# A four-layer graph network on one core: an order of its own for the first five periods, and a later filter

### What is the reference?

```python
def reference(x, adj, ...):                       # x, adj: (64, 128, 128)
    # layer 0: tanh scores, masked softmax by adj, weighted sum of h = x @ W
    x = _layernorm(x + _L0_gnn_ref(x, adj, W0, a0))
    # layer 1: leaky-relu scores, softmax, plus adj @ h, leaky relu
    x = _layernorm(x + _L1_gnn_ref(x, adj, W1, a1))
    # layer 2: for every pair (i, j): leaky_relu(g_r[i] + g_l[j]), 8 heads of 16,
    #          dotted with w_attn, masked softmax over j, weighted sum of g_r
    x = _layernorm(x + _L2_gnn_ref(x, adj, W_l, W_r, w_attn))
    # layer 3: radial filter of the "distances" adj (0 or 1) through
    #          ssp(f @ fw1 + fb1) @ fw2 + fb2, messages, ssp(agg @ ow1 + ob1) @ ow2 + ob2
    x = _layernorm(x + _L3_gnn_ref(x, adj, ...))
    return x
```

### What was edited?

Five periods written out, and the filter two periods later.

The five first periods (`u` = -1 to 4, where the first only turns graph 0) get a written-out list on each engine, `first_periods()`; the general list starts at `u = 5`. One-time work of the fourth layer moves to later periods (`filter_exponents` from 1 to 2; `filter_radial`, `filter_hidden`, `filter_bias`, `filter_softplus`, `output_row` and `output_row_kept` from 2 to 3; `filter_values`, `filter_scaled`, `out1_matrices` and `out1_kept` from 3 to 4), and stands at other places among the calls. SyncE issues the inputs of graphs 0 to 3 each ahead of a layer's weights, and two of the four loads for layer 0 go to ScalarE's queue. No operation is added or removed.

```diff
+FIRST = 5
...
+            def loads_early():
+                period(0)
+                load(weights0[1:2], s_w0)
+                period(1)
+                load(weights1, s_w1)
+                period(2)
+                load(weights2, s_w2)
+                period(3)
+                load(weights3, s_w3)
-            load(weights0, s_w0)
+            load(weights0[0:1], s_w0)
+            loads_early()
...
-            in_main_loop(period)
+            in_main_loop(period, 4)
...
 TensorE
             def filter_hidden(u):
-                if u != 2:
+                if u != 3:
...
             def filter_values(u):
-                if u != 3:
+                if u != 4:
...
+            def first_periods():
+                turn0(at(-1, -1))
+                columns0(0)
+                project0(at(0, 0))
+                attend0(at(0, 0))
+                turn0(at(0, -1))
+                turn_weights1(0)
+                project0(at(1, 0))
+                columns1(0)
+                turn_weights2(1)
+                turn12(1)
+                attend0(at(1, 0))
+                project12(1)
...
+                project0(at(3, 0))
+                filter_hidden(3)
+                turn12(3)
+                project12(3)
+                attend0(at(3, 0))
+                turn0(at(3, -1))
+                pair_sums(3, 4)
+                row_factors(at(3, 1))
+                output_row(3)
+                attend1(at(3, 1))
+                pair_sums(3, 5)
...
+                project12(4)
+                pair_sums(4, 0)
+                filter_values(4)
+                pair_sums(4, 1)
...
+                attend0(at(4, 0))
+                out1_matrices(4)
+                finish_scores(at(4, 4), 1)
+                attend1(at(4, 1))
+                transpose_probs(at(4, 4), 0)
...
             turn_weights0()
-            in_main_loop(period)
+            first_periods()
+            in_main_loop(period, FIRST)
...
 ScalarE
+            for to, source in weights0[2:]:
+                act.dma_start(to, source).then_inc(s_w0, 16)
             nc.scalar.preload_act_table_set("exp_and_others")
...
+            def first_periods():
...
+                copy_turned0(at(3, 0))
+                filter_radial(3)
+                copy_h0(at(3, 0))
+                relu_mix1(at(3, 2))
+                copy_turned12(3)
+                tanh_scores0(at(3, 0))
+                exp_scores0(at(3, 0))
+                copy_projected(3)
+                tiles(3, 4)
+                factors1(at(3, 1))
+                filter_softplus(3)
+                tiles(3, 5)
+                tiles(3, 6)
+                copy_nbr1(at(3, 1))
+                copy_turned0(at(4, 0))
+                tiles(3, 7)
...
 VectorE
+            def first_periods():
+                check_adj(at(0, 0))
+                recip0(at(0, 0))
+                add0(at(0, 0))
+                stats0(at(0, 0))
+                variance0(at(0, 0), 0)
+                check_adj(at(1, 0))
+                weights1_ready(0)
+                weights2_scaled(0)
+                normed_three(0)
+                score_matrices(1)
+                max1(at(1, 1), at(1, LAG))
...
+                variance1(at(2, 2), 2)
+                variance0(at(2, 0), 2)
+                filter_exponents(2)
+                recip1(at(2, 1))
+                check_adj(at(3, 0))
+                mixed1(at(2, 1))
+                normed_three(2)
+                leaky1(at(3, 2))
+                add1(at(3, 2))
+                filter_bias(3)
...
+                tiles(3, 4)
...
+                weights1(at(3, 1))
+                output_row_kept(3)
+                tiles(3, 7)
...
+                exponents1(at(4, 1))
+                filter_scaled(4)
+                tiles(4, 4)
+                tiles(4, 5)
+                out1_kept(4)
...
 GpSimd
+            def first_periods():
+                weights0(at(0, 0))
+                mask(at(3, LAG))
+                mask(at(4, LAG))
+                shifted_three(0)
...
+                weights0(at(3, 0))
+                tiles(3, 4)
+                tiles(3, 5)
+                tiles(3, 6)
+                tiles(3, 7)
+                shifted_three(3)
+                rstd_three(3)
+                tiles(4, 0)
...
```

More of the change, by code:

```diff
@@ L902, in build, with in_main_loop @@
                     (w2f[:, :], fw2), (win[:, :], w_in2f), (ow1s[:, :], ow1)]
-        def in_main_loop(period):
-            for u in range(-1, B + LAST_STAGE):
+        def in_main_loop(period, first=-1):
+            for u in range(first, B + LAST_STAGE):
                 period(u)
@@ L1201, in period @@
                 output_row(u)
+            def first_periods():
[11 more added lines that the diff above has]
+                project12(1)
+                row_factors(at(1, 1))
+                turn0(at(1, -1))
+                attend1(at(1, 1))
+                project0(at(2, 0))
+                turn12(2)
+                project12(2)
+                attend0(at(2, 0))
+                row_factors(at(2, 1))
+                attend1(at(2, 1))
+                turn0(at(2, -1))
+                project0(at(3, 0))
[9 more added lines that the diff above has]
+                pair_sums(3, 5)
+                pair_sums(3, 6)
+                pair_sums(3, 7)
+                turn12(4)
+                project0(at(4, 0))
+                finish_scores(at(4, 4), 0)
+                project12(4)
+                pair_sums(4, 0)
+                filter_values(4)
+                pair_sums(4, 1)
+                pair_sums(4, 2)
+                pair_sums(4, 3)
+                row_factors(at(4, 1))
+                attend0(at(4, 0))
[3 more added lines that the diff above has]
+                transpose_probs(at(4, 4), 0)
+                pair_sums(4, 4)
+                pair_sums(4, 5)
+                pair_sums(4, 6)
+                turn0(at(4, -1))
             turn_weights0()
-            in_main_loop(period)
+            first_periods()
+            in_main_loop(period, FIRST)
             last_phase_tensor(pe)
@@ L1387, in period @@
                 tiles(u, 7)
-            in_main_loop(period)
+            def first_periods():
+                copy_turned0(at(0, 0))
+                copy_h0(at(0, 0))
+                tanh_scores0(at(0, 0))
+                exp_scores0(at(0, 0))
+                copy_turned0(at(1, 0))
+                copy_h0(at(1, 0))
+                tanh_scores0(at(1, 0))
+                exp_scores0(at(1, 0))
+                copy_turned12(1)
+                copy_projected(1)
+                factors1(at(1, 1))
+                copy_turned0(at(2, 0))
+                copy_nbr1(at(1, 1))
+                copy_h0(at(2, 0))
+                tanh_scores0(at(2, 0))
+                relu_mix1(at(2, 2))
+                copy_turned12(2)
+                exp_scores0(at(2, 0))
+                copy_projected(2)
+                factors1(at(2, 1))
+                copy_nbr1(at(2, 1))
+                copy_turned0(at(3, 0))
[14 more added lines that the diff above has]
+                tiles(3, 7)
+                relu_mix1(at(4, 2))
+                tiles(4, 0)
+                copy_turned12(4)
+                copy_h0(at(4, 0))
+                tanh_scores0(at(4, 0))
+                tiles(4, 1)
+                copy_projected(4)
+                tiles(4, 2)
+                tiles(4, 3)
+                exp_scores0(at(4, 0))
+                factors1(at(4, 1))
+                exps(at(4, 4), 0)
+                tiles(4, 4)
+                tiles(4, 5)
+                copy_nbr1(at(4, 1))
+                tiles(4, 6)
+                exps(at(4, 4), 1)
+                copy_probs(at(4, 4), 0)
+                tiles(4, 7)
+            first_periods()
+            in_main_loop(period, FIRST)
             last_phase_scalar(act)
@@ L1466, in filter_exponents @@
             def filter_exponents(u):
-                if u != 1:
+                if u != 2:
                     return
@@ L1707, in period @@
                 leaky1(at(u, 2))
+                filter_scaled(u)
                 tiles(u, 1)
@@ L1716, in period @@
                 tiles(u, 3)
-                filter_scaled(u)
                 max1(at(u, 1), at(u, LAG))
@@ L1742, in period @@
                 mixed1(at(u, 1))
+            def first_periods():
[10 more added lines that the diff above has]
+                max1(at(1, 1), at(1, LAG))
+                recip0(at(1, 0))
+                exponents1(at(1, 1))
+                add0(at(1, 0))
+                stats0(at(1, 0))
+                weights1(at(1, 1))
+                variance0(at(1, 0), 1)
+                check_adj(at(2, 0))
+                recip1(at(1, 1))
+                mixed1(at(1, 1))
+                normed_three(1)
+                leaky1(at(2, 2))
+                add1(at(2, 2))
+                weights2_ready(1)
+                max1(at(2, 1), at(2, LAG))
+                exponents1(at(2, 1))
+                recip0(at(2, 0))
```

(77 more changed lines are left out.)

### Where does the old version spend its time?

How to read it: one execution, slowest core, us unless ns; L and a number is a source line. 1 busy time by engine, 2 the same in 40 slices (tenths; PEclk the granted TensorE clock), 3 DMA queues, 4 the chain that set the end, 5 groups by cost and what they waited for, 6 DMA issues and landing times.

```text
span 1098.7 us, 25710 instructions
## 1 busy us (share of the span) xinstructions
PE 1042.0 (95%) x8474; PEld 533.3 (49%) x8474; DVE 1014.9 (92%) x2435; ACT 1031.3 (94%) x2810; POOL 998.3 (91%) x834
## 2 busy tenths in 40 slices
PE   4599999999999999999999999999999999999794
PEld 3445545555455554555545555445554454543352
DVE  4489999999999999999999999999999999998396
ACT  2489999999999999999999999999999999999597
POOL 1399999999999999999999999999999999999475
PEclk9999999999999999999999999999999999999897
DMA  2000000000000000000000000000000000000013
GB/s 51 3 10 11 11 11 7 11 11 11 11 6 12 11 11 10 7 11 10 11 12 6 11 11 11 12 6 11 11 11 11 7 10 9 2 2 1 1 58 97
DMA packets 29807, 14.86 MB, mean 14 GB/s; under 512 B 3927, under 2 KB 29676, under 8 KB 29676
## 3 DMA queue, kind: packets, MB, share of 16 engines
q1 hardware_dynamic: 29676, 13.20, 4.2%
HBM read 9.00 MB, written 4.19 MB: 12 GB/s over the span
## 4 chain that ended last, share of the span: by engine, by line
ACT 66%; issue 17%; PE 3%; DVE 3%; POOL 1%; ACTq 0%; DVEq 0%; POOLq 0%
ACT Z L1248 17%; ACT Z L1246 12%; ACT prob L1257 11%; ACT pT L1266 5%; ACT turned L1274 3%; ACT sT L1346 2%; ACT exp L1301 2%; ACT nbr L1334 2%; ACT gl L1314 1%; ACT gx L1315 1%; ACT x12T L1282 1%; ACT tanh L1294 1%; POOL Z L1770 1%; ACT relu L1352 1%; ACT near L1359 1%
## 5 line engine op out<-in xcount | busy, mean ns | idle before, releaser
L1770 POOL TENSOR_TENSOR Z<-gl,gx 128x896 f32<-128x896 f32 x512 | 845.9, 1684 | 12.1 <-ACT gr L1316 11.5
L1531 DVE TENSOR_TENSOR Z<-bank,gx 128x1024 f32<-128x1024 f32 x512 | 608.0, 1210 | 0.0
L1248 ACT ACTIVATE Z<-Z 128x896 f32<-128x896 f32 x512 | 518.5, 1013 | 4.6 <-POOL Z L1770 4.6
L1037 PE MATMUL bank<-Z,ssum 128*32 128x512 f32 x4096 | 480.7, 597 | 2.7 <-issue 1.8
L1246 ACT ACTIVATE Z<-gl,gr 128x128 f32<-128x128 f32 x512 | 238.8, 466 | 0.0
L1037 PEld LDWEIGHTS bank<-Z,ssum 128*32 128x32 f32 x4096 | 126.0, 111 | 225.9 <-issue 186.2
L1257 ACT ACTIVATE prob<-bank,negmax 128x128 f32<-128x128 f32 x512 | 152.5, 431 | 0.0
L1048 PE MATMUL bank<-gl,slin 128*128 128x512 f32 x256 | 131.4, 595 | 0.0
L1266 ACT ACTIVATE pT<-bank 128x512 f32<-128x512 f32 x128 | 88.0, 687 | 2.0 <-PE bank L1066 2.0
L1540 DVE TENSOR_REDUCE negmax<-bank 128x4 f32<-128x512 f32 x128 | 87.2, 681 | 1.2 <-PE bank L1051 1.2
L1066 PE MATMUL bank<-ident,prob 128*128 128x128 f32 x512 | 77.5, 274 | 2.4 <-ACT prob L1257 2.3
(11 more groups left out here) (192 smaller groups left out, 1714.4 us busy)
## 6 DMA issues: line engine op xcount, KB each, us to landing
xin<-x_dram SPq DMA_DIRECT2D x64, 64.0 KB, 2.0
adj_a<-adj_dram SPq DMA_DIRECT2D x64, 64.0 KB, 1.8
out_dram<-Z SPq DMA_DIRECT2D x16, 256.0 KB, 2.3
vec<-L_gnn_w_attn_dram SPq DMA_DIRECT2D x8, 0.1 KB, 1.6
ident<-ident_dram SPq DMA_DIRECT2D x1, 64.0 KB, 2.0
w0x<-L_gnn_W_dram SPq DMA_DIRECT2D x1, 64.0 KB, 2.0
vec<-L_gnn_a_dram SPq DMA_DIRECT2D x4, 0.5 KB, 2.1
w1x<-L_gnn_W_dram SPq DMA_DIRECT2D x1, 64.0 KB, 1.9
```

The costliest lines, as they stand in the source:

```text
L1037: last = mm(E[half][32 * c:32 * c + 32, :], ssum[:, t, :], Z[:, half, t, c::4, :], start=(t == 0), stop=False, skip_group_check=True)
L1248: A(Z[:, half, t, last:TILES, :], Z[:, half, t, last:TILES, :], ACT.Relu).then_inc(s_za, 1)
L1531: V.tensor_tensor(Z[:, half, t, 0:count, :], bcast(GL[g.slot2][:, 0:N].rearrange("p (a j) -> p a j", a=1), [F, count, N]), bcast(minus_gr, ...
L1770: G.tensor_tensor(Z[:, half, t, first:TILES, :], bcast(gl[:, g.slot2:g.slot2 + 1, :], [F, TILES - first, N]), bcast(minus_gr, [F, TILES - ...
```

### How long did it take before?

| | |
|---|---|
| median of 3 runs | 1101.05 us (1100.59 to 1102.15) |
| the profiled execution, its own time | 1100.45 us |
| its span in the profile | 1098.7 us |
| TensorE (PE) busy | 1042.0 us (95%) |
| VectorE (DVE) busy | 1014.9 us (92%) |
| ScalarE (ACT) busy | 1031.3 us (94%) |
| GpSimd (POOL) busy | 998.3 us (91%) |
| chain that ended last, by engine | ACT 66%, issue 17%, PE 3%, DVE 3%, POOL 1% |

### What was expected?

It took ScalarE and GpSimd to bound the kernel once the first tile exists. Gains of 2.4, 4, 3.7 and 0.6 us sum to 10.7, less 1.7 given back: 1101.05 - 9 = 1092.0 us, range 1088.5 to 1096.0 us.

### Did it help?

The edit saved 0.78% of the run time.

The changed kernel took 1092.3 us (median of 4 runs, 1092.15 to 1093.74); the kernel before, timed beside it, took 1101.09 us. The ratio is 0.9922, with a 95% interval of 0.9907 to 0.9936. The profiled span fell from 1098.7 to 1090.4 us, by 8.3 us.

What follows compares the result with a forecast made beforehand.

Steps and rivals of the forecast that it cites:

- What bounds the kernel: After graph 0's first pair tile, ScalarE (99.38 us busy of 100) and GpSimd (97.50 us) were said to bound the kernel.
- Filter behind the first tile: Fourth layer's filter moved behind the first tile: 4 us for the second-layer output, 3.7 us for its transposed copy.
- First layer: Graph 0's reciprocal on VectorE taken at once, not behind weight work: 2.4 us counted of 3.3 us.
- Inputs ahead of small weights: In the opening loads, issuing inputs before small weights was to give about 0.6 us.
- The first tile near 36.6 us: Start of graph 0's first pair tile, forecast from a sum of 10.7 us off the old 47.26 us.
- Given back: Filter's ScalarE work, two table loads and three short steps, falling among the first tiles: 1.7 us subtracted.
- The settled pace: After the fill: the change was said to touch only the fill before the first tile.
- The filter's two terms: The 4 us for the second-layer output and 3.7 us for its transposed copy, both waits behind the filter.
- the order and the loads: In the fill: 2.4 us for graph 0's earlier reciprocal and about 0.6 us for inputs ahead of small weights.
- The forecast's way to the other side: Filter's chain among the tiles stalls TensorE, tile buffers fill, time 1104 us; chance of slower by over 0.2%: 0.02.

### Why was the prediction right?

The main cause: the first pair tile of graph 0 starts 9.8 us sooner (37.47 us instead of 47.26 us), and the engines stay nearly full behind it, so 8.3 us of the profiled span and 8.8 us of the time (1101.09 to 1092.3 us) go. Some two thirds of the earlier start (6.1 us) come from the filter's new place and one third (3.7 us) from the order of the other calls with the new loads. In the time the two are about even: with the filter put back to its old place the ratio is 0.9961, half of the gain. How much of the start is kept depends on where the filter's calls then stand.

- **What bounds the kernel.** The forecast said that ScalarE and GpSimd bound it once the first tile exists, so that an earlier first tile is the gain. The gain held, and so did ScalarE's part: over the settled stretch from 200 to 300 us it is busy 99.32 us after and 99.38 us before, and it has 69% of the chain that ended last. That GpSimd bounds the kernel too is not shown: it has 1% of that chain. TensorE, which the forecast left out, is as busy as ScalarE in that stretch (99.41 us) and has 8% of the chain.
- **Filter behind the first tile: 4 us plus 3.7 us forecast.** The 4 us were for the second layer's output, which stood behind the filter, and the 3.7 us for the way from there to the first tile, where the projection stood behind the filter's products. With the new order and the filter at its old place the first tile starts at 43.53 us, so the filter's place is worth 6.1 us of the 9.8. The first part is well sized: the second layer's output of graph 0 is written at 35.45 us in that kernel and at 30.81 us in the changed one, 4.6 us apart. The second is too large: from that output to the first tile it is 9.5 us in the kernel before, 8.1 us with the new order and the old filter place, and 6.7 us after. Of 2.9 us won there, half is the filter's products and half the order.
- **First layer, 2.4 us forecast.** Graph 0's reciprocal was to run at once instead of behind weight work on VectorE. This step failed as it was put. The reciprocal indeed runs at 10.53 us instead of 14.11 us, but the layer's output is written at 16.54 us (16.46 before). VectorE does the weight scaling ahead of it until about 16.6 us, and GpSimd's power for its normalization stands behind the attention weights of graph 1 and starts at 15.49 us. What the order won, 3.7 us by the kernel with the filter at its old place, it won later. In the changed kernel ScalarE copies that output in transposed form at 17.51 instead of 18.63 us, since graph 1's projection, behind whose copy it stood (18.46 us), is copied at 14.03 us; the second layer's output is 2.3 us sooner with the filter at its old place (35.45 for 37.74 us), and the other 1.4 us come behind it.
- **Inputs ahead of small weights, 0.6 us forecast.** With the loads as before the first tile came 0.3 to 0.5 us later, and the time shows no difference (a ratio to the kernel before of 0.9921, against 0.9922), though its intervals are too wide to show one of that size.
- **The first tile near 36.6 us** came at 37.47 us: the sum of the terms was 10.7 us, and it is 9.8.
- **Given back, 1.7 us forecast, for the filter's table loads among the first tiles.** The lead fell by 1.5 us from graph 0 to the end (9.79 to 8.30 us); that the table loads did it is not shown. Half of it is lost by graph 5 (0.76 us). This half goes with the filter among the tiles: four traces with the new order and the filter there lose 0.8 to 1.4 us by graph 5, the one with the filter at its old place loses none (3.72 us of lead at graph 0, 3.75 us at graph 5). Which of the filter's steps costs it is open. Without the two table loads ScalarE was 2.9 us less busy from 40 to 50 us and as much was lost by graph 5 (0.92 us), but in a trace in which TensorE's sums ran slower; and with the loads TensorE did wait 0.86 us for a tile that ScalarE made behind them. The time without them, 1092.45 us (ratio 0.9914, with an interval of 0.9898 to 0.9931), cannot tell an effect of 1 us.
- **The settled pace, unchanged in the forecast.** The other half of the return (0.73 us) is a slower settled pace: 32 periods took 487.55 us in the kernel before and 487.95 us after. The pace goes with the kernel: two traces of the changed kernel with the old loads show 487.97 and 487.98 us, while the changed kernel without the table loads, the one with the filter at its old place and the two with the old order and a later filter show 487.52 to 487.55 us. Why, no run shows.

The size came out near the forecast in part by luck, because errors cancelled. The filter's two terms were 1.6 us too high together (7.7 for 6.1 us), and the order and the loads 0.7 us too low (3.0 for 3.7 us). The return was sized nearly right (1.7 for 1.5 us), but half of it arose in a stretch that the forecast took as unchanged.

The forecast's way to the other side was real. With the filter alone made later, and all but two of its calls left at their places in the general lists, the first tile came at 40.75 us but the kernel took 1108.95 us (ratio 1.0061): GpSimd stood still for 12.3 us at one wait while the filter's steps waited for each other. With the same calls moved beside better neighbours it took 1098.97 us (0.9974), and of 6.6 us won at the first tile 1.5 us were left at graph 5. The new order with the filter left at its old place took 1097.31 us (0.9961). Neither part alone gives more than about half of the gain.

The Trainium skill, "ScalarE: Activation LUTs", section "What ACT_TABLE_LOAD costs", states about 1283 ns for a table load and about 1380 ns more for a drain. The load agrees (1.28 us in every row here). The drain does not show: in the changed kernel the first load runs from 40.34 to 41.62 us and the next activation starts at 41.63 us.

### What carries over to other kernels?

In the fill of a software pipeline, follow the first item to the stage that bounds the kernel, and ask of every call ahead of it on each engine whether that item needs it; one-time work that it does not need belongs behind. Then place each step of the moved work so that what it waits for is already done: the filter made later was worth 2.7 us or a loss of 6.9 us by the places of its calls alone, with the rest of the order unchanged. A wait that is shortened counts only up to the next wait on the same item: 3.6 us at one reciprocal were gone at the next normalization. And an effect of under 1 us in the opening is not read from one trace of each kernel: two traces of the same kernel had its second graph 1.5 us apart.

### What did the runs show of the hardware?

The granted clock of the profile does not tell TensorE's pace in the opening. In the changed kernel it is 1.00, the higher of the two levels (2.4 GHz), from 0 to 40 us, but the two matmuls of a 128x128 projection took 0.63 us at 31.3 us and 0.39 us at 49.6 us. In the kernel with the filter alone made later they took 0.64 us at 65.4 us, and there the granted clock of 60 to 70 us is 0.50, the lower level (1.2 GHz); it had fallen between 52 and 53 us, when TensorE had done nothing since 50.8 us. The Trainium skill, "TensorE: Matmul & The Clock Gate", Part 1, states that the slower clock is the state at rest and that activity releases it. The matmul times agree with that.

This pace moves the opening. With the old loads, 24 sums of the first tiles took 3.79 us in one trace of the kernel and 5.07 us in another, though the granted clock from 40 to 50 us reads 0.66 in the first and 1.00 in the second, and the projection copy of the second graph came 1.5 us later in the second (53.70 for 52.18 us). Later in the same traces 24 such sums took 2.90 us in both.
